# Eight-core layer norm, scan and gated network by a seven-product scheme: w3's order of sums, loads and waits, and the last gate products of the first layer on VectorE

## The diff under test

In w3 (all units but the first) the sums S1 and S2 for the next unit are made after x12 was read out, where they stood ahead of x11. The load of `xnd` is issued in unit 2 after the last residual load, where it was issued in unit 0; X1 to X4 are made in unit 3, in three portions, where they were made after unit 1. The stores get a semaphore for each of two sets of buffers, and the second chunk's first pair waits for fewer of them. In the last pair of the first layer VectorE makes the products B11 and B21 in GpSimd's place, and S4 for h1's first unit comes ahead of C21.

```diff
@@ SyncE, w3
+                        if c:
+                            for t in range(2):
+                                for b in range(4):
+                                    e.wait_ge(s_out[t][b], 32)
                         load_residual(0)
                         e.wait_ge(s_pe, PE_AT["P", n - 1, 4])
                         load_residual(1)
-                        if c == 0:
+                    elif j < 3:
+                        for b in range(4):
+                            e.wait_ge(s_out[(j - 1) % 2][b], 16 * (2 * c + 1))
+                        load_residual(j + 1)
+                        if c == 0 and j == 2:
                             e.wait_ge(s_xnst, 16)
                             e.dma_start(out=sl[PLACES[1, "h1"]["X"]][:, :], in_=xnd).then_inc(s_xnld, 16)
-                    elif j < 3:
-                        for b in range(4):
-                            e.wait_ge(s_out[b], 16 * (4 * c + j))
-                        load_residual(j + 1)
@@ GpSimd, first layer
+                    if p == 15:
+                        continue
                     e.wait_ge(v_c21, n + 1)
                     for h, name in enumerate(("B11", "B21")):
                         e.tensor_tensor(opnd(c, "h1", name, p), half(gate0, h), half(c21_big, h), MUL).then_inc(g_u0, 1)
@@ VectorE, first_layer
                 if pr == 0 and c:
                     for b in range(4):
-                        e.wait_ge(s_out[b], 64)
+                        e.wait_ge(s_out[0][b], 32)
...
                 e.tensor_tensor(u2_big(c), D[:, :], u2_big(c), ADD).then_inc(v_c12, 1)
+                if pr == 15:
+                    weight_sum(group_of(n) + 1, 4)
...
                 e.tensor_tensor(c21_big, B[:, :], s1_big(c), ADD).then_inc(v_c21, 1)
                 if pr == 15:
-                    weight_sum(group_of(n) + 1, 4)
+                    e.wait_ge(v_c21, n + 1)
+                    e.wait_ge(a_g0, 2 * pairs_upto(n))
+                    for h, name in enumerate(("B11", "B21")):
+                        e.tensor_tensor(opnd(c, "h1", name, 15), half(gate0, h), half(c21_big, h), MUL).then_inc(g_u0, 1)
@@ VectorE, outputs
                 e.tensor_tensor(q_o, D, s1_o, ADD).then_inc(v_q, 1)
-                if q + 1 < NCH * NQ:
-                    weight_sum(q + 1, 1)
-                    weight_sum(q + 1, 2)
...
                 e.scalar_tensor_tensor(x22, B, sb_, x22, MUL, ADD).then_inc(v_c22, 1)
+                if c == 0 and j == 3:
+                    x_sums(1, (3, 2))
...
                 e.scalar_tensor_tensor(x12, D, sa, x12, MUL, ADD).then_inc(v_c12, 1)
+                if q + 1 < NCH * NQ:
+                    weight_sum(q + 1, 1)
+                    weight_sum(q + 1, 2)
+                if c == 0 and j == 3:
+                    x_sums(1, (1,))
...
                 e.scalar_tensor_tensor(x21, B, sb_, x21, MUL, ADD).then_inc(v_c21, 1)
-                if c == 0 and j == 1:
-                    x_sums(1)
+                if c == 0 and j == 3:
+                    x_sums(1, (4,))
@@ ScalarE, first_layer, ahead of gate1
+                if c and pr == 0:
+                    e.wait_ge(s_out[1][1], 32)
```

More of the change, by code:

```diff
@@ L217, in build_nc @@
         s_rx = [[sem("s_rx%d_%d" % (t, i)) for i in range(4)] for t in range(2)]
-        s_out = [sem("s_out%d" % i) for i in range(4)]
+        s_out = [[sem("s_out%d_%d" % (t, i)) for i in range(4)] for t in range(2)]
         s_pe = sem("s_pe")
@@ L495, in _ @@
                         e.dma_start(out=outT[o * P:(o + 1) * P, c * C + h * HT: c * C + (h + 1) * HT], in_=t
-                                    ).then_inc(s_out[b], 16)
-            for b in range(4):
-                e.wait_ge(s_out[b], 16 * 8)
+                                    ).then_inc(s_out[j % 2][b], 16)
+            for t in range(2):
+                for b in range(4):
+                    e.wait_ge(s_out[t][b], 64)
         @block.gpsimd
@@ L803, in weight_sum, with x_sums @@
                     e.tensor_tensor(ssum(4), blk(q, 1), ssum(2), SUB).then_inc(v_S[4], 1)
[L805 to L816, removed]
+            def x_sums(c, ks):
+                for k in ks:
+                    if k == 3:
+                        if c == 0:
+                            e.wait_ge(v_xn, 8)
+                        else:
+                            e.wait_ge(s_xnld, 16)
+                        out, t, u, op = x_sum3(c, 3), x_blk(c, 1, 1), x_blk(c, 0, 1), SUB
+                    elif k == 2:
+                        e.wait_ge(v_X[3], c + 1)
+                        out, t, u, op = x_sum3(c, 2), x_sum3(c, 3), x_blk(c, 0, 0), ADD
+                    elif k == 1:
+                        out, t, u, op = x_blk(c, 0, 1), x_blk(c, 0, 1), x_blk(c, 0, 0), SUB
+                    else:
+                        e.wait_ge(v_X[2], c + 1)
+                        out, t, u, op = x_sum3(c, 4), x_blk(c, 1, 0), x_sum3(c, 2), SUB
+                    e.tensor_tensor(out, t, u, op).then_inc(v_X[k], 1)
             def t3(c, layer, k0, k1):
@@ L1113, in _ @@
             residual(1, 5)
-            x_sums(0)
+            x_sums(0, (3, 2, 1, 4))
             residual(1, 6)
```

## The computation

```python
x = x + block_cumsum(layernorm(x) @ W.T + bias)       # x: 8 x 2048 x 1024, blocks of 1024
y = layernorm(x)
h = silu((y @ w1.T) * s1) * ((y @ w2.T) * s2)         # 1024 -> 4096
h = gelu((h @ h1.T) * sh1)                            # 4096 -> 4096
h = gelu((h @ h2.T) * sh2)                            # 4096 -> 4096
x = x + (h @ w3.T) * s3                               # 4096 -> 1024
```

## Where the time went without the edit

| | |
|---|---|
| time, median of 3 runs | 2314.82 us (2314.78 to 2314.84) |
| the profiled execution: its own time, span of its slowest core | 2329.64 us, 2328.1 us |
| spans of the 8 cores | 2301.1 to 2328.1 us |
| TensorE busy, matmuls | 2252.3 us (97%), 10051 |
| VectorE busy | 1142.1 us (49%) |
| ScalarE busy | 501.9 us (22%) |
| GpSimd busy | 369.5 us (16%) |
| shares of the chain that ended last | TensorE 85%, DMA 5%, VectorE 4%, issue 3% |
| GpSimd's gate product, 128x512 | 1605 ns each (L545) |
| VectorE's sum of two 128x512 float blocks, one from PSUM | 692 ns each (L905) |

### Its profile

One profiled execution on the slowest core, in us unless ns is written; L12 is line 12 of the kernel. 1 busy time (PEld: TensorE's weight loads), 2 busy tenths in 40 slices (PEclk: granted clock), 3 DMA queues, 4 the chain that ended last, 5 costly groups with the idle time before them and its releaser, 6 DMA issues.

```text
span 2328.1 us, 28490 instructions; the slowest of 8 cores (2301.1 to 2328.1 us)
## 1 busy us (share of the span) xinstructions
PE 2252.3 (97%) x10051; PEld 1010.3 (43%) x10256; DVE 1142.1 (49%) x1112; ACT 501.9 (22%) x711; POOL 369.5 (16%) x484
## 2 busy tenths in 40 slices
PE   5999999999999999999989999999999999999999
PEld 2434344444444444444434444444444444444444
DVE  7767896333334533333655679433333533333374
ACT  4445442111111111111102554111111111111100
POOL 0024452001000010000102456000010000100000
PEclk9888999999999999999999999999999999999999
DMA  7734554655658556565996445445454664544584
GB/s 237 151 85 63 105 86 79 110 93 99 105 86 172 92 98 106 87 111 88 193 186 123 78 82 93 88 87 117 82 106 99 145 122 82 110 95 92 110 200 123
DMA packets 87692, 259.94 MB, mean 112 GB/s; under 512 B 10497, under 2 KB 25857, under 8 KB 86274
## 3 DMA queue, kind: packets, MB, share of 16 engines
q0 software_dynamic: 50688, 184.57, 46.2%
q1 hardware_dynamic: 36002, 73.42, 10.8%
q10 hardware_dynamic: 864, 0.10, 0.0%
HBM read 408.00 MB, written 34.60 MB: 190 GB/s over the span
## 4 chain that ended last, share of the span: by engine, by line
PE 85%; DMA 5%; DVE 4%; issue 3%; SPq 1%; ACT 1%; POOL 1%; DVEq 0%; another core or an unknown queue 0%; ACTq 0%; POOLq 0%
PE ps L686 69%; PE ps L644 12%; PE ps L601 2%; DMA sl<-sp 1%; DMA sp<-tmp 1%; DMA sl<-xT 1%; DVE sums L803 1%; DMA tmp<-x1d 1%; DMA raw<-w3w 1%; SPq L415 1%; PE ps L579 1%; PE ps L581 1%; DVE sl L844 0%; DMA outT<-sl 0%; DVE sums L787 0%
## 5 line engine op out<-in xcount | busy, mean ns | idle before, releaser
L686 PE MATMUL ps<-sl,raw 128*128 128x512 bf16 x4515 | 1020.2, 381 | 19.8 <-POOL sl L551 6.5
L686 PE MATMUL ps<-sl,sums 128*128 128x512 bf16 x3387 | 765.9, 379 | 6.4 <-DVE sums L793 2.3
L686 PEld LDWEIGHTS ps<-sl,raw 128*128 128x128 bf16 x4608 | 451.6, 98 | 566.8 <-issue 28.5
L686 PEld LDWEIGHTS ps<-sl,sums 128*128 128x128 bf16 x3456 | 337.5, 98 | 411.5 <-issue 4.4
L644 PE MATMUL ps<-sl,raw 128*128 128x512 bf16 x1004 | 241.2, 391 | 11.0 <-DVE sl L844 5.4
L905 DVE TENSOR_TENSOR tmp<-ps,tmp 128x512 f32<-128x512 f32 x60 | 41.5, 692 | 379.5 <-PE ps L686 360.5
L644 PE MATMUL ps<-sl,sums 128*128 128x512 bf16 x753 | 182.7, 391 | 6.4 <-DVE sums L803 5.4
L507 POOL DMA_DIRECT2D raw<-h2w x128 | 67.5, 530 | 706.6 <-PE ps L686 682.7
L1218 ACT ACTIVATE sl<-ps,sh_sb 128x512 bf16<-128x512 f32 x64 | 44.0, 687 | 591.6 <-PE ps L686 562.4
L507 POOL DMA_DIRECT2D raw<-h1w x128 | 68.2, 535 | 620.7 <-PE ps L686 573.4
L644 PEld LDWEIGHTS ps<-sl,raw 128*128 128x128 bf16 x1024 | 100.7, 100 | 141.5 <-issue 47.4
(11 more groups left out here) (105 smaller groups left out, 1243.4 us busy)
## 6 DMA issues: line engine op xcount, KB each, us to landing
raw<-h1w POOLq DMA_DIRECT2D x128, 512.0 KB, 7.9
raw<-h2w POOLq DMA_DIRECT2D x128, 512.0 KB, 8.5
raw<-w POOLq DMA_DIRECT2D x64, 512.0 KB, 8.1
raw<-w3w POOLq DMA_DIRECT2D x32, 512.0 KB, 11.9
sp<-tmp SPq DMA_DIRECT2D x120, 128.0 KB, 9.5
x1d<-sl SPq DMA_DIRECT2D x16, 512.0 KB, 3.4
sl<-sp SPq DMA_DIRECT2D x8, 1024.0 KB, 8.9
sl<-sp SPq DMA_DIRECT2D x8, 896.0 KB, 11.7
```

The lines of the kernel that those rows point to most:

```text
L686: m = e.matmul(one_bank(n, p), lhs(group_of(n), p)[:, k * P:(k + 1) * P], opnd(c, layer_of(i), RHS[p], k), start=(opens and k == 0), stop= ...
```

## Forecast, written ahead of the run

TensorE, busy 97% of the span, sets the end, so only its idle and slow stretches can be won. Gains of 11.6, 8.3 and 1 us sum to 20.9; less 2 to 3 us for new waits: 2296.5 us, range 2290 to 2307.

## Timing with the edit

Change in run time: -0.98%.

The kernel after takes 2291.5 and 2291.8 us, against 2314.8 us before on the same chip: a ratio of 0.9902, 95% interval [0.9881, 0.9923], about 23 us faster. The profiled execution took 2291.82 us; its slowest core is core 4, span 2290.1 us.

What follows compares the result with a forecast made beforehand.

Steps and rivals of the forecast that it cites:

- h1's start: First unit of h1, both chunks: without the 3.3 us wait for GpSimd's product and 2.5 us slower matmuls, 11.6 us saved.
- The price of the two products: Last pair before h1: VectorE makes B11 and B21 at about 0.7 us each, ending some microseconds before TensorE asks.
- w3, unit 1 of the first chunk: With S1 and S2 behind x12, P4's 6.0 us wait for x22 and the slow stretch after it go: 8.3 us.
- the wait of 2.3 us for S2 in unit 1: First chunk's w3: residuals landed late beside xnd's load; with xnd later the wait may go, half counted, 1 us.
- The 2 to 3 us that the forecast took off for new waits: VectorE shares time with more sums at h1's start, and xnd is wanted sooner after issue: 2 to 3 us lost.
- the strongest way to a slower kernel: Second chunk's first product: xnd, issued some 60 us later, lands late, holding VectorE and TensorE over 20 us; about 2318 us.

## Afterwards

### Why the prediction was right, and the steps of it that fell

The forecast was 2296.5 us in a range of 2290 to 2307; measured were 2291.5 to 2291.8, ratio 0.9902 [0.9881, 0.9923]: 5 us below the forecast and under 2 us inside the range. The main cause is as forecast: TensorE, busy 97% of the time, was spared two kinds of pauses, and with each pause the slow matmuls that followed it. In the last pair of the first layer VectorE's gate products took the pause out of the start of h1, in both chunks of tokens (with that part alone the kernel took 0.9960 of the time before, 9.3 us less; with that part alone put back it took 11 us more than the new kernel). In w3 it is that VectorE makes its sums of weight blocks for the next unit, S1 and S2, behind most of its read-outs of results and no longer ahead of them (these sums put back alone: 12 us more). The two add up.

**h1's start: 11.6 us forecast, 11.8 measured on core 4 (6.0 + 5.8).** The forecast took a pause of 3.3 us and 2.5 us of slower matmuls behind it for each chunk. On core 4 the pause was 3.25 us in the first chunk, and the product behind it (P2, 16 matmuls) went from 6.05 to 3.61 us. TensorE's timeline on that core, before, and then after:

```profile
346.93 0.59 PE L686 MATMUL ps<-sl,raw 128*128 128x512 bf16 x1 [3.25 <-POOL sl L551]
347.31 0.63 PE L686 MATMUL ps<-sl,sums 128*128 128x512 bf16 x1
348.46 6.05 PE L686 MATMUL ps<-sl,raw 128*128 128x512 bf16 x16 [0.52 <-ACT tmp L1216]
```

```profile
347.47 3.61 PE L694 MATMUL ps<-sl,raw 128*128 128x512 bf16 x16 [0.73 <-ACT tmp L1243]
```

Two matmuls ahead of the 16 were slow as well. From 0.38 us a matmul (6.05/16) to 0.23 (3.61/16): that is the granted clock, which goes between 1.2 and 2.4 GHz. In the 8 us from the end of the second chunk's pause on it was 0.57 of full on average before (core 0), in 10 us at the same place after (core 4) 1.00. Nearly half of what such a pause cost came behind it.

**The price of the two products was too low: 2.47 us, not 2 x 0.7.** On core 4, in the second chunk, VectorE made them from 1417.92 to 1420.39 while GpSimd made its own two (1417.11 to 1419.84), and TensorE wanted them at 1421.56. The forecast had them ready some microseconds early; it was 1.2 us, which sufficed. The Trainium skill, page "SBUF — State Buffer", section "Who interferes with whom", holds that the port pair which VectorE and GpSimd share is an exclusive lock and the only place where engines contend in SBUF. VectorE's sums at this place agree with such a cost: before, with GpSimd at its second pair of products, the sum of 128x1536 took 1.91 us, and 0.95 after, with GpSimd idle. So do the products: on every core each ended some 0.55 us after the GpSimd product beside it, as if it had waited for that one; a bf16 sum of their shape, 128x512, took 0.42 us after with GpSimd idle. The lock itself was not isolated here. The timelines of before (core 0) and of after (core 4):

```profile
1452.96 3.37 POOL L551 TENSOR_TENSOR sl<-tmp 128x512 bf16<-128x512 bf16 x2
1453.41 1.91 DVE L819 TENSOR_TENSOR sl<-sl 128x1536 bf16<-128x1536 bf16 x1
```

```profile
1422.58 0.95 DVE L833 TENSOR_TENSOR sl<-sl 128x1536 bf16<-128x1536 bf16 x1
```

**w3, unit 1 of the first chunk: 8.3 us forecast, 8.4 measured on core 4.** The forecast took, from core 0, a wait of 6.0 us and 2.3 us of slow matmuls behind it. On core 4 before, VectorE stood 8.4 us at S1, with the read-outs of two results, x11 and x22, behind it, and P4, the unit's last product on TensorE, waited 4.9 us for x22 (on cores 2 to 7 the wait was 4.1 to 10.0 us). That the two totals agree is partly luck. On core 4 the wait of 4.93 us and the slow matmuls behind it (8.75 us for 32, where 7.07 is usual) come to 6.6 us. Another 1.7 us lie behind the unit's earlier pause of 2.25 us for S2: that pause stayed, but the 32 matmuls behind it went from 8.75 to 7.07 us. On cores 2 to 7 unit 1 took 8.1 to 13.3 us less.

On core 0 the profile names TensorE as what ended VectorE's pause at S1. The forecast put it down to a load, and rightly so: of TensorE, S1 there waits only for P5, which had ended 10 us before, and on the other seven cores the pause (7.6 to 13.5 us) ended with a load of w3's weights.

The forecast named the sum's place as the reason, and that holds; what it left out is why the load was so late. The 2 MB load of `xnd`, the second chunk's input, ran beside it on the same 16 DMA engines. The four weight loads issued there took 21.4 us on core 4 before, and 12.1 with `xnd` later; with only that load put back early they took 21.2 us again (core 0). Core 4's timeline and DMA issues before, then the DMA issues after:

```profile
1148.51 8.75 PE L686 MATMUL ps<-sl,sums 128*128 128x512 bf16 x32 [2.25 <-DVE sums L793]
1166.55 1.22 DVE L787 TENSOR_TENSOR sums<-raw 128x2048 bf16<-128x2048 bf16 x1 [8.41 <-DMA raw<-w3w]
1172.56 8.75 PE L686 MATMUL ps<-sl,raw 128*128 128x512 bf16 x32 [4.93 <-DVE sl L1009]
```

```profile
raw<-w3w POOLq DMA_DIRECT2D x4, 512.0 KB, 21.4
```

```profile
raw<-w3w POOLq DMA_DIRECT2D x4, 512.0 KB, 12.1
```

With the new order of the sums and `xnd` loaded early, unit 1 took 24.3 to 28.3 us, as in the new kernel (24.2 to 28.3). With the old order and `xnd` loaded late it took 25.9 to 28.6 us: on cores 3 and 4 P4 had no wait left, on the other six one of 0.2 to 2.5 us, so `xnd` makes most of the load's lateness in unit 1, but not all. And moving the load without the order carries the wait along: with the old order the weights loaded beside `xnd` in unit 2 took 20.5 us, unit 3 took 32.0 us instead of 24.2 (core 4) and the kernel took 12 us more. The order without the load's move is worth all of w3's gain (0.9907 of the time before, against 0.9902): S1 behind the read-outs found its weights landed on every core, though they took 21.2 us on core 0. The stores' new semaphores and the later place of X1 to X4, the sums made from `xnd`, were in both of these runs; what they are worth by themselves was not measured.

**The step that fell: the wait of 2.3 us for S2 in unit 1, of which the forecast counted half as gone, blaming the load of `xnd` for late residuals.** It is still there, 2.25 us on core 4, and 1.8 to 2.3 us on cores 0, 3, 4 and 6. That residuals are late is right: on core 4 VectorE stood 3.4 us for the first one ahead of S1 and S2. VectorE's timeline on core 4 after:

```profile
1133.89 0.75 DVE L1055 SCALAR_TENSOR_TENSOR tmp<-ps,s_sb,tmp 128x512 f32<-128x512 f32 x1 [3.36 <-DMA tmp<-x1d]
```

In the traces of all six kernels, the two compared and the four variants, the wait for S2 stands on the 24 of 48 cores where VectorE had stood for this residual (0.8 to 4.3 us), and on no other. But `xnd` is not what makes the residual late: after, it is issued 66 us behind the residual, which still came some 16 us after its own issue, and with `xnd` put back early the wait for S2 was 2.25 us, too (core 0). SyncE issues that residual only when the spilled operands have landed (it waited 9.9 us for them on core 4 after); issuing it earlier was not tried.

**What the forecast missed, in its favour.** The first pair of the second chunk lost a wait of 1.2 to 5.1 us (cores 2 to 6), since VectorE no longer waits there for the stores of the last unit. TensorE's waits there before, core 2, and VectorE's timeline:

```profile
PE ps L644 <- DVE tmp L860: 5.1, 1, 5.1
```

```profile
1245.31 1.23 DVE L860 TENSOR_TENSOR tmp<-ps,sl 128x1024 f32<-128x1024 f32 x1 [5.67 <-DMA outT<-sl]
```

And w3 of the second chunk fell from between 101.3 and 103.6 us (cores 2 to 7) to 100.7: VectorE had waited for weights at S1 there as well, which on core 0, the core that the forecast was read from, cost TensorE only 0.2 us of waits. On core 4 these two came to 2.9 us. The 2 to 3 us that the forecast took off for new waits did not appear: `xnd`, issued some 60 us later than before, landed 10 us before its use, so the strongest way to a slower kernel, a late `xnd`, did not occur. These 2.9 us and the 2 to 3 us, less the 1 us counted for S2, make up most of the 5 us between forecast and measurement.

### What to carry to other kernels

Put work that may wait for a load behind the work that the bottleneck engine waits for, and only then ask whether the load can be moved: here moving the load alone moved the wait to the next weights loaded beside it. Count a pause of TensorE with the slow matmuls behind it, here 3.3 us and again 2.5 us. Read waits on more than one core of the trace: a wait of 5 us on core 2 was absent on core 1, and with w3's sums put back a wait that was gone on core 4 was still 2.5 us on core 0.

### What the runs showed of the hardware beyond what was expected

A pause as short as 2.2 us was followed by slow matmuls on some cores and not on others. After the kernel's 2.16 us pause in w3, core 0 took 8.75 us for 32 matmuls, at a granted clock of 0.79 over 8 us; after 2.25 us at the same place core 4 took 7.07 us, at 1.00. What made the difference was not found. TensorE's timeline, core 0 after:

```profile
1144.58 8.75 PE L694 MATMUL ps<-sl,sums 128*128 128x512 bf16 x32 [2.16 <-DVE sums L801]
```
